# The subtraction for the low part of the context's keys, on GpSimd instead of VectorE

## The edit

VectorE's subtraction goes from its place between `r_normed` and `normed` to GpSimd, between the bias sum and the copy `r_kept`. The initial credit of the semaphore moves along. Operands and the semaphore are the same.

```diff
         def _(pool):
-            credit(pool, ("rstd_ready", 1), ("var_eps", 1), ("bias_added", 1), ("v_spread", 1),
+            credit(pool, ("rstd_ready", 1), ("var_eps", 1), ("bias_added", 1), ("ctx_stacked", 1), ("v_spread", 1),
...
                     xt = X[:, f.cols(D)]
                     pool.tensor_tensor(xt, xt, bproj[:], ALU.add).then_inc(S["bias_added"], 1)
+                    pool.wait_ge(S["ctx_hi"], f.done())
+                    pool.tensor_tensor(parts(f.par, 2, 0, 0, 8), CK[:, f.cols(D)].rearrange("p (h d) -> p h d", h=H),
+                                      parts(f.par, 2, 8, 0, 8), ALU.subtract).then_inc(S["ctx_stacked"], 1)
                 if c:
...
         def _(dve):
-            credit(dve, ("stats", 1), ("moments", 1), ("normed", 1), ("lo_ready", 1), ("ctx_stacked", 1),
+            credit(dve, ("stats", 1), ("moments", 1), ("normed", 1), ("lo_ready", 1),
...
-                if f:
-
-                    dve.wait_ge(S["ctx_hi"], f.done())
-                    dve.tensor_tensor(parts(f.par, 2, 0, 0, 8), CK[:, f.cols(D)].rearrange("p (h d) -> p h d", h=H),
-                                      parts(f.par, 2, 8, 0, 8), ALU.subtract).then_inc(S["ctx_stacked"], 1)
                 if l:
```

## The computation

```python
x = x + tanh(g_xattn[0]) * L0_xattn(layernorm(x), ctx)      # the stage of the change
x = x + tanh(g_ffn[0])   * L0_ffn(layernorm(x))             # experts, one per token, and a shared one
x = x + tanh(g_xattn[1]) * L1_xattn(layernorm(x), ctx, mask)
x = x + tanh(g_ffn[1])   * L1_ffn(layernorm(x))

def L0_xattn(x, context):
    q, k, v = split_heads(x @ w_qkv.T)
    extra_k, extra_v = split_heads(context)
    k = concatenate([extra_k, k]); v = concatenate([extra_v, v])
    attn = softmax((q * scale) @ k.T)
    return (attn @ v) @ w_proj.T + b_proj
```

## Baseline

| | |
|---|---|
| median of three runs | 486.18 us (483.99 to 486.38) |
| profiled execution: time, span | 484.45 us, 482.9 us |
| TensorE matmul busy | 440.3 us, 91% |
| VectorE busy | 364.1 us, 75% |
| GpSimd busy | 304.4 us, 63% |
| ScalarE busy | 277.1 us, 57% |
| mean granted TensorE clock | 0.979 |

### Its profile

The page is one execution under the profiler, slowest core; times in us unless marked ns, Lnnn a source line. Parts: engine busy times, 40 slices in busy tenths (PEclk is TensorE's granted clock), DMA queues, the critical chain, the costliest instruction groups (busy, mean ns, idle before and its releaser), DMA issues. The chain is left out here.

```text
span 482.9 us, 20351 instructions
## 1 busy us (share of the span) xinstructions
PE 440.3 (91%) x6871; PEld 347.3 (72%) x6872; DVE 364.1 (75%) x1137; ACT 277.1 (57%) x775; POOL 304.4 (63%) x698
## 2 busy tenths in 40 slices
PE   5779999999999999988988999969996899999998
PEld 3556777766766667664578888846654898989997
DVE  3668999898989898745788665635667788888984
ACT  2468899888888888754244544441343343434431
POOL 3746654476767676677615655678625989998530
PEclk9899999999999999999999999997999699999999
DMA  7964211211111111100435677621000011111001
GB/s 230 416 167 38 48 39 25 27 37 35 33 34 33 33 33 35 27 20 27 146 120 182 223 219 223 210 66 35 16 7 12 24 40 40 40 44 31 24 24 34
DMA packets 37394, 37.38 MB, mean 77 GB/s; under 512 B 20440, under 2 KB 31504, under 8 KB 36816
## 3 DMA queue, kind: packets, MB, share of 16 engines
q0 software_dynamic: 7552, 20.20, 13.2%
q1 hardware_dynamic: 29200, 16.06, 13.0%
q10 hardware_dynamic: 576, 0.26, 0.2%
HBM read 24.82 MB, written 7.86 MB: 68 GB/s over the span
## 5 line engine op out<-in xcount | busy, mean ns | idle before, releaser
L974 DVE TENSOR_REDUCE negm<-PS 128x8 f16<-128x1024 f32 x64 | 77.8, 1216 | 0.3 <-PE PS L1361 0.2
L711 ACT ACTIVATE pexp<-PS 128x512 f32<-128x512 f32 x128 | 69.4, 595 | 8.9 <-PE PS L1376 7.8
L1718 PE MATMUL PS<-w,vp 128*128 128x128 f32 x512 | 63.7, 279 | 0.0
L1718 PEld LDWEIGHTS PS<-w,vp 128*128 128x128 f32 x512 | 61.0, 195 | 0.0
L1389 PEld LDWEIGHTS PS<-pexp,vp 128*32 128x32 f32 x2048 | 33.1, 109 | 26.4 <-issue 21.7
L1389 PE MATMUL PS<-pexp,vp 128*32 128x64 f32 x2048 | 48.7, 224 | 0.6 <-ACT ktp L748 0.3
L1612 PE MATMUL PS<-xsT,wst 128*128 128x128 f32 x320 | 44.4, 282 | 3.3 <-DVE stack L1211 1.3
L1612 PEld LDWEIGHTS PS<-xsT,wst 128*128 128x128 f32 x320 | 38.8, 191 | 8.0 <-issue 7.2
L576 POOL DMA_INDIRECT sorted_x<-VALL,posu x32 | 33.6, 1050 | 13.4 <-issue 7.1
L526 POOL TENSOR_TENSOR ve<-mv,epsc 128x2 f32<-128x2 f32 (+1 forms) x39 | 7.6, 196 | 54.2 <-DVE mv L1010 43.6
L606 POOL DMA_DIRECT2D wst<-in_rt_gate_up_dram x40 | 21.6, 540 | 29.2 <-PE PS L1612 20.9
(11 more groups left out here) (243 smaller groups left out, 1230.4 us busy)
## 6 DMA issues: line engine op xcount, KB each, us to landing
wst<-in_rt_gate_up_dram POOLq DMA_DIRECT2D x40, 256.0 KB, 3.5
xs<-sorted_x SPq DMA_DIRECT2D x40, 64.0 KB, 3.0
sorted_y<-YS POOLq DMA_DIRECT2D x40, 64.0 KB, 2.9
out_dram<-X SPq DMA_DIRECT2D x32, 64.0 KB
X<-in_x_dram SPq DMA_DIRECT2D x1, 1536.0 KB, 8.5
CK<-in_ctx_k_dram SPq DMA_DIRECT2D x1, 1536.0 KB, 11.8
CV<-in_ctx_v_swapped_dram SPq DMA_DIRECT2D x1, 1536.0 KB, 17.5
rdn<-in_rt_down_dram POOLq DMA_DIRECT2D x1, 1024.0 KB, 10.9
```

What stands on the lines that cost most here:

```text
L711: nc.scalar.activation(pexp[:, j, :], PS[:, 2 + j % 2, :], ACT.Exp).then_inc(S["exped"], 1)
L974: dve.tensor_reduce(negm[:, a.par, :, 2 * half:2 * half + 2].rearrange("p g j -> p j g"), PS[:, 0:2, :].rearrange("p j (g k) -> p j g k", ...
L1718: nc.tensor.matmul(PS[:, 6 + y.par, 0:D], z[:, y.par, e, :], w1[:, e * D:e * D + D], start=(e == 0), stop=False)
```

## A guess before measuring

TensorE was taken as the bound, busy 166.13 of 170.00 us. Five times 0.9 and four times 0.6 made 6.9 us, less about 2.5 returned, some 4 us of loss: 490.2 us, range 484.5 to 496.

## Measured

Change in run time: +1.4%.

| | before | after |
|---|---|---|
| median | 485.62 us (10 runs, 483.32 to 487.52) | 492.26 us (10 runs, 489.03 to 496.21) |
| ratio | | 1.0143, 95% interval 1.0101 to 1.0185 |
| span of the profiled execution | 482.9 us | 488.7 us |
| VectorE busy | 364.1 us | 358.7 us |
| GpSimd busy | 304.4 us | 315.5 us |

The work moved as written: VectorE is busy 5.4 us less, GpSimd 11.1 us more. The time rose by 6.6 us.

A forecast was written before the change was run, and what follows sets the result against it.

The forecast's parts named there:

- Ordinary steps: Attention pipeline steps without score product or expert choice ahead of L526: loop forecast at 5.8 us, just the period of 5.77.
- the loop: Attention cycle from L1459 through projection, VectorE's statistics, GpSimd's root, spreads, bias and subtraction back to L1459: 5.8 us ordinarily.
- The subtraction's duration: The new subtraction on GpSimd, put at 0.5 us against 0.59 us for the bias sum of that shape.
- Steps behind score and scatter: Steps where GpSimd's score product and scatter precede L526, 3.00 us after L1459: loop of 6.4 us, once in four tiles.
- Steps behind an expert choice: Steps where VectorE's expert choice delays L526 to 3.29 us after L1459: loop of 6.7 us, once in four tiles.
- VectorE's relief and slack: Time returned in the attention pipeline by taking L1042 off VectorE and by present slack: about 2.5 us.
- The way to the other side: GpSimd's subtraction nearer 0.35 us, VectorE's earlier start moving the whole loop forward: 483.5 us; faster by over 0.5% had chance 0.16.

## Afterwards

### Why the prediction was right on the sign and the cause, and where it missed

**The main cause.** In this kernel TensorE has its instructions in a fixed order, and one of them, the turn of the context keys, waits for the low part. On VectorE the low part was ready in time. On GpSimd, last behind the inverse roots, four value spreads and the bias sum, it comes too late twice in four tiles: 5.3 us of waits, against 0.7 before, in the settled attention stage (eleventh to last tile), which went from 126.40 to 129.51 us. With the same subtraction on the same engine, but first in its step, no such wait is left, the stretch takes 124.84 us and the kernel 482.78 us against 485.4. So it is the place in GpSimd's order, and not the speed or the load of GpSimd as such, that made the kernel slower. The cause holds in the settled pipeline: with GpSimd on the job only from the ninth tile on, the stretch took 130.27 us and the kernel 490.4 against 486.86; only for the first eight tiles, 126.38 us and 483.35, a time under the 486.86 that isn't explained.

**Ordinary steps break even: they don't wait, but their period was misread.** The prediction added the loop up (turn, projection, VectorE's statistics, GpSimd's chain, turn) to 5.8 us against a period of 5.77. All nine waits stand in steps behind a score product with scatter or behind an expert choice; none in another. But the 5.77 us, from 121.37 to 127.14, is no ordinary step: GpSimd's score product stands in it, at 121.43. The other kinds of step were longer already. The next turns in the kernel before:

```profile
133.39 0.61 PE L1459 MATMUL PS<-ident,stack 128*128 128x128 f16 x8
139.59 0.62 PE L1459 MATMUL PS<-ident,stack 128*128 128x128 f16 x8
145.62 0.61 PE L1459 MATMUL PS<-ident,stack 128*128 128x128 f16 x8
```

and the same four steps in the changed kernel:

```profile
123.74 0.61 PE L1457 MATMUL PS<-ident,stack 128*128 128x128 f16 x8
130.24 0.61 PE L1457 MATMUL PS<-ident,stack 128*128 128x128 f16 x8 [0.66 <-POOL stack L558]
136.70 0.61 PE L1457 MATMUL PS<-ident,stack 128*128 128x128 f16 x8 [0.48 <-POOL stack L558]
142.85 0.62 PE L1457 MATMUL PS<-ident,stack 128*128 128x128 f16 x8
148.85 0.61 PE L1457 MATMUL PS<-ident,stack 128*128 128x128 f16 x8
```

The step behind the score product went from 5.77 to 6.50 us, that behind the expert choice from 6.25 to 6.46, and the two others from 6.20 and 6.03 to 6.15 and 6.00. So each kind has to be compared with its own period: against 5.8 us for both, the prediction had a loss of 0.6 and one of 0.9 us.

**The subtraction's duration: 0.5 us forecast, 0.42 us measured.** The forecast leaned on a bias sum of 0.59 us. That one ran beside VectorE's subtraction; with none beside it, in the changed kernel, the bias sum took 0.44 to 0.56 us. The undisturbed subtraction on VectorE took 0.28 us, a ratio of 1.5. The Trainium skill, "GPSIMD Engine Reference", section 3.1, gives 1.96 for a two-input sum of 2,048 columns; here, at 128 columns, the measurement decides.

**Steps behind score and scatter: under-sized.** The prediction took their loop as 6.4 us, with the roots starting 3.00 us after the turn as in the trace before. The move itself pushes the score product and the scatter back on GpSimd, which the sum left out: the roots started at 101.86, 3.49 us after the turn at 98.37, and the next turn came at 105.10, 6.73 us on. That step is the longest of its kind; the three others took 6.49 to 6.51 us. The waits there were 0.65 to 0.89 us.

**Steps behind an expert choice: over-sized.** Forecast 6.7 us, measured 6.46 (105.10 to 111.56), with waits of 0.48 us. Together the two kinds were forecast at 13.1 us and took 12.95 to 13.2: the two errors cancel, and that is luck.

**VectorE's relief and slack: 2.5 us forecast, in one sum and with no row behind it.** With the subtraction left out of the kernel altogether, the settled stretch fell by 1.6 us, to 124.79. So the waits cost about 4.7 us there (129.51 less 124.84) and the relief gave 1.6 back: 3.1 us net, near the 4 that was forecast.

**The step that missed: the sum stopped at the attention loop.** It forecast some 4 us in all, and the median rose by 6.6. What the move does to the clock and behind the loop was put at nothing. In the kernel before, 48 runs scatter by mean granted clock, and a straight line through them falls by 3.9 us for each 0.01 of clock, to 485.6 us at 0.979. A line through the twelve runs of the changed kernel gives 489.7 us there: 4.1 us at like clock. Its mean over the runs was 0.970 against 0.977, and 0.007 at the slope of the kernel before is about 2.7 us.

The loss beyond the loop shows in the profiles behind the stage, where the last tiles drain. From the 26th to the last of VectorE's statistics of the normed rows (L1010 before, L1013 after) it took 29.51 us before and 32.04 us after. Of these 2.5 us, 1.4 fall into one step, at a granted clock of 1.00. GpSimd's copy of values (L544) waited 1.48 us there for a scatter. The kernel before didn't wait in that step, though it did in two later ones, for 0.91 and 1.19 us. Before:

```profile
195.81 0.18 DVE L1010 BATCH_NORM_AGGREGATE mv<-str_ 128x2 f32<-128x6 f32 x1
...
198.13 0.29 POOL L544 COPY vp<-VALL 64x128 f32<-64x128 f32 x1
...
201.70 0.18 DVE L1010 BATCH_NORM_AGGREGATE mv<-str_ 128x2 f32<-128x6 f32 x1
```

and after:

```profile
200.68 0.18 DVE L1013 BATCH_NORM_AGGREGATE mv<-str_ 128x2 f32<-128x6 f32 x1
...
204.46 0.29 POOL L544 COPY vp<-VALL 64x128 f32<-64x128 f32 x1 [1.48 <-DMA sorted_x<-VALL,posu]
...
207.97 0.18 DVE L1013 BATCH_NORM_AGGREGATE mv<-str_ 128x2 f32<-128x6 f32 x1 [0.47 <-DVE str_ L1002]
```

The rest falls where the clock was lower (window, then busy us of each engine, then the granted clock); before:

```profile
205.00:210.00 5.00, 4.54 (x130) 3.35 (x130) 1.74 (x7) 3.76 (x11) 3.19 (x9) 1.00 0.06 17
210.00:215.00 5.00, 4.25 (x98) 3.22 (x87) 2.40 (x12) 2.27 (x6) 3.51 (x8) 1.00 0.06 18
```

and after:

```profile
205.00:210.00 5.00, 3.85 (x108) 2.74 (x108) 3.24 (x12) 2.10 (x5) 3.52 (x11) 1.00 0.06 19
210.00:215.00 5.00, 4.76 (x97) 3.63 (x100) 1.38 (x7) 2.84 (x8) 3.55 (x10) 0.66 0.06 17
```

After 3.85 us of TensorE work in one window the clock in the next was 0.66; from 212 to 214 us it was 0.50, the level of 1.2 GHz. Whether the waits bring this on, or the clock falls so by chance, is not settled: the clock there was low also in the kernel with the subtraction first on GpSimd (0.95 from 190 to 225 us), and 1.00 in the one with it ahead of the bias sum.

The longer drain itself goes with GpSimd's additional work, wherever it stands in the step. It took 30.56 us with the subtraction first, 30.69 us with it ahead of the bias sum, and 29.45 to 29.57 us in the kernels without additional work on GpSimd in the last tiles. Each figure is from one profiled execution, and why the scatter was waited for isn't shown. So the place is the cause in the settled pipeline; behind it some 1 us looks like a cost of the load, which single profiles don't prove.

**The way to the other side.** The prediction named an earlier start of the loop as the way to a faster kernel, at 483.5 us. It didn't come with this order of GpSimd's work. It came, at 482.78 us, with the subtraction first, whose operands had been there since the step before.

### What to carry to other kernels

An operation that moves to an idler engine takes its signal's place in that engine's order with it. Add up the loop from the instruction that waits, through the new engine's queue, back to that instruction, for each kind of step and against that kind's own period, and count also how far the new work pushes back what stands behind it. If the operands are there early, put the operation first in the step: here the same move was worth 0.6% faster in front and 1.4% slower at the back.

### What the runs showed of the hardware

VectorE's subtraction of two operands in SBUF took 277 ns at best, and up to 547 ns, though its shape never changed; with a like subtraction on GpSimd beside it its median went from 376 to 527 ns. The Trainium skill, "SBUF — State Buffer", section "Who interferes with whom", says that a VectorE instruction with two SBUF inputs contends with a GpSimd instruction that reads SBUF; these rows agree. The loss can also be on the other side: at 126.55 us of the kernel before both engines began together, VectorE's subtraction took 0.28 us, and GpSimd's bias sum 0.59 us, where it took 0.45 us at 104.11 us of the changed kernel. GpSimd's subtraction, with no like one on VectorE beside it, kept to 417 to 437 ns:

```profile
L558 POOL TENSOR_TENSOR stack<-CK,stack x32: 417/424/437, 12.0 to 197.7; 128x128 f16<-128x128 f32 x32
```

The spread of one kernel's times was mostly that of its clock: 482.28 us at a mean granted clock of 0.989 and 489.49 us at 0.969, in runs of the kernel before.
